# Dense routing logits, one bias product per tile, and a reordered routing tail in a four-layer kernel

### What is the reference?

```python
feat = jnp.einsum('nf,hfo->hno', x, W)
...
out = jnp.einsum('hnm,hmo->hno', alpha, feat) + b[:, None, :]
out = jnp.transpose(out, (1, 0, 2)).reshape(out.shape[1], -1)
return jax.nn.elu(out)
...
router_logits = x_flat @ gate_w.T               # 2048 tokens x 512, 8 experts
top_w, sel = jax.lax.top_k(router_logits, TOPK)
top_w = jax.nn.softmax(top_w, axis=-1)
tw = jnp.zeros((n, E), dtype=x.dtype).at[tok_ids, sel].add(top_w)
```

### What was edited?

The bias: VectorE overwrites row 0 of the low part with the high part's row, the matrix gets ones in its first two rows, and one product per tile adds both parts. The logits of batches 0 to 2 are computed the other way round: the 8 gate columns are the stationary side and all 512 rows of the batch the moving side (4 products), ScalarE copies the 8 x 512 result out of PSUM, and four small transposes bring it back to rows. These steps interleave with the turning of the next batch. Batch 3 keeps the old form. All four counts now follow batch 3's logits; the statistics of batch 3 follow its choice; the softmax weights are scaled once for all tiles, and the token table is made ahead of the weights. In the expert stage TensorE runs ten transposes of the identity between its first transposes and its first product.

```diff
+    def pe_logits_across(self, pe, c):
+        if c == 0:
+            pe.wait_ge(self.gw_ready, 1)
+        else:
+            pe.wait_ge(self.lgT_done, c)
+        pe.wait_ge(self.x_copied[c], TB)
+        for d in range(DC):
+            ins = pe.matmul(self.LG[0:E, :], self.gw_centred[:, d, :], self.x_t[c % 2][:, d, :], start=(d == 0),
+                            stop=(d == DC - 1))
+        ins.then_inc(self.lt_done, 1)
+
+    def act_logits(self, act, c):
+        act.wait_ge(self.lt_done, c + 1)
+        if c >= 1:
+            act.wait_ge(self.lg_done, c)
+        act.copy(self.lgT[:, :], self.LG[0:E, :]).then_inc(self.lgT_done, 1)
+
+    def pe_logits_back(self, pe, c):
+        if c >= 2:
+            pe.wait_ge(self.lg_made, c - 1)
+        pe.wait_ge(self.lgT_done, c + 1)
+        for i in range(TB):
+            ins = pe.transpose(self.LT[c % 2][:, E * i:E * i + E], self.lgT[:, P * i:P * i + P], self.ident[0:E, 0:E])
         ins.then_inc(self.lg_done, 1)
...
-    def dve_scale(self, chain, c):
+    def dve_scale(self, chain):
-        s = slice(TB * c, TB * c + TB)
-        dve.wait_ge(self.exped, c + 1)
+        dve.wait_ge(self.exped, B)
...
     def dve_places(self, chain):
-        for c in range(B - 1):
-            self.dve_scale(chain, c)
...
-                pool.memset(first_raw[0:1, :], 1.0).then_inc(first_made, 1)
+                pool.memset(first_raw[0:2, :], 1.0).then_inc(first_made, 1)
...
-                        pe.wait_ge(b1_lo_done, 1)
+                        pe.wait_ge(b1_lo_done, 2)
...
                     pe.matmul(bank, first[:, :], b1_lo[:, :], start=True, stop=False)
-                    pe.matmul(bank, first[:, :], b1_hi[:, :], start=False, stop=False)
...
-                lo.pe_logits(pe, 0)
+                lo.pe_logits_across(pe, 0)
                 turn_batch(1)
-                lo.pe_logits(pe, 1)
+                lo.pe_logits_back(pe, 0)
+                lo.pe_logits_across(pe, 1)
                 turn_batch(2)
-                lo.pe_logits(pe, 2)
-                rank.pe_count(pe, 0)
+                lo.pe_logits_back(pe, 1)
                 pe.wait_ge(bounds_ready, 1)
...
+                lo.pe_logits_across(pe, 2)
                 turn_batch(3)
+                lo.pe_logits_back(pe, 2)
                 lo.pe_logits(pe, 3)
+                rank.pe_count(pe, 0)
                 for c in range(1, B):
                     rank.pe_count(pe, c)
                 rank.pe_index(pe)
...
                 act.wait_ge(wsum_made, 1)
+                lo.act_logits(act, 0)
                 copy_batch(1)
                 norm_batch(0)
+                lo.act_logits(act, 1)
+                copy_batch(2)
                 rank.act_exp(act, 0)
-                copy_batch(2)
+                lo.act_logits(act, 2)
+                copy_batch(3)
                 norm_batch(1)
                 rank.act_exp(act, 1)
-                copy_batch(3)
                 norm_batch(2)
...
+                dve.wait_ge(b1_lo_done, 1)
+                dve.tensor_copy(b1_lo[0:1, :], b1_hi[0:1, :].bitcast(F32)).then_inc(b1_lo_done, 1)
...
                 for c in range(B):
-                    if c >= 2:
+                    if c == B - 2:
                         stats(c)
-                    if c == B - 1:
                         limits()
                     lo.dve_logits(dve, c)
                     rank.dve_choose(chain, c)
+                stats(B - 1)
                 rank.dve_places(chain)
-                rank.dve_scale(chain, B - 1)
+                rank.dve_scale(chain)
+                rank.dve_tokens(chain)
                 rank.dve_weights(chain)
-                rank.dve_tokens(chain)
...
             turn_rows(0, 1)
+            for _ in range(10):
+                pe.transpose(HB[:, 0:P], ident[:, :], ident[:, :])
             pe.wait_ge(x_lo_done, 1)
             pe.wait_ge(gu_lo, 1)
             product(GATE, 0, slice(0, 1), 0).then_inc(gate_done, 1)
```

More of the change, by code:

```diff
@@ L181, with __init__ @@
     XN, BANKS = 8, 3
-    def __init__(self, sb, sem, outer, dram, x_t, turn_banks, GS, LT):
+    def __init__(self, sb, sem, outer, dram, x_t, turn_banks, GS, LT, LG=None):
         self.dram, self.rt, self.X, self.ident, self.negh = dram, outer["route"], outer["X"], outer["ident"], outer["negh"]
         self.x_t, self.turn_banks, self.GS, self.LT = x_t, turn_banks, GS[:, 0:E], LT
+        self.LG = LG
+        if LG is not None:
+            self.lgT = sb("lgT", [E, N])
+            self.lgT_done, self.lt_done = sem("lgT_done"), sem("lt_done")
         self.gw = sb("gw", [P, DC, E])
@@ L284, in pe_logits @@
         ins.then_inc(self.lg_done, 1)
+    def pe_logits_across(self, pe, c):
[19 more added lines that the diff above has]
+            ins = pe.transpose(self.LT[c % 2][:, E * i:E * i + E], self.lgT[:, P * i:P * i + P], self.ident[0:E, 0:E])
+        ins.then_inc(self.lg_done, 1)
     def dve_logits(self, dve, c):
@@ L345, in __init__ @@
         self.IDX, self.TAB, self.LAST = idx_bank[:, 0:2 * REAL], tab_bank[0:1, 0:P], tab_bank[0:1, P:2 * P]
-        self.const, self.index_made, self.scaled = sem_("const"), sem_("index_made"), sem_("scaled")
+        self.const, self.index_made = sem_("const"), sem_("index_made")
         self.shifted, self.exped, self.kept, self.summed = (sem_(n) for n in ("shifted", "exped", "kept", "summed"))
@@ L427, in pe_count @@
             pe.matmul(self.TOT, self.ones[:, :], self.ksum[:, B, :], start=True, stop=True).then_inc(self.counted, 1)
-    def dve_scale(self, chain, c):
+    def dve_scale(self, chain):
         dve, link = chain.eng, chain.link
-        s = slice(TB * c, TB * c + TB)
-        dve.wait_ge(self.exped, c + 1)
[L434 to L438, removed]
+        dve.wait_ge(self.exped, B)
+        link(dve.tensor_tensor(self.ex[:, :, :], self.keep[:, :, :], self.ex[:, :, :], ALU.mult))
+        link(dve.tensor_reduce(self.den[:, :], self.ex[:, :, :], AX.X, ALU.add))
+        link(dve.reciprocal(self.den[:, :], self.den[:, :]))
+        link(dve.tensor_tensor(self.tw[:, :, :], self.ex[:, :, :], self.den[:, :].unsqueeze(2).broadcast_to([P, T, E]),
+                               ALU.mult))
     def dve_weights(self, chain):
@@ L445, in dve_weights @@
         link(ins)
-        dve.wait_ge(self.scaled, B)
         for at in (self.low, self.high):
@@ L670, in gat_rows @@
         lo = Logits(sb, sem, outer, dram, [c_raw[:, :, :], w_raw[:, 1:, :]], HBANK[0:Logits.BANKS],
-                    FBANK[0], FBANK[1:3])
+                    FBANK[0], FBANK[1:3], FBANK[0])
         rank = Rank(sb, sem, outer, lo, HBANK[3], HBANK[0], HBANK[1], outer["route"]["got"],
```

### Where does the old version spend its time?

One profiled execution on the slowest core, in us unless ns is written; L12 is line 12 of the kernel. 1 busy time (PEld: TensorE's weight loads), 2 busy tenths in 40 slices (PEclk: granted clock), 3 DMA queues, 4 the chain that ended last, 5 costly groups with the idle time before them and its releaser, 6 DMA issues.

```text
span 1031.5 us, 15385 instructions
## 1 busy us (share of the span) xinstructions
PE 967.9 (94%) x4811; PEld 828.7 (80%) x4811; DVE 650.9 (63%) x1449; ACT 392.4 (38%) x698; POOL 332.3 (32%) x417
## 2 busy tenths in 40 slices
PE   4999829999999999979999999999999999999997
PEld 3889818999988888858788888888888888888885
DVE  7988653442342553574897886858858857565446
ACT  4875434453443543342333442432423314222121
POOL 0356024664456753733220310322212310101020
PEclk8997559999999999999999999999999999999999
DMA  8477319886678744376374516563353552645551
GB/s 338 170 145 172 123 53 345 283 295 230 210 281 288 268 152 124 114 250 217 126 234 184 163 59 227 204 215 123 85 191 142 185 168 77 189 141 171 193 151 54
DMA packets 67761, 189.26 MB, mean 183 GB/s; under 512 B 8016, under 2 KB 8144, under 8 KB 66448
## 3 DMA queue, kind: packets, MB, share of 16 engines
q0 software_dynamic: 38064, 117.20, 36.3%
q1 hardware_dynamic: 29600, 70.89, 19.3%
HBM read 140.09 MB, written 50.60 MB: 185 GB/s over the span
## 4 chain that ended last, share of the span: by engine, by line
PE 73%; DVE 6%; issue 2%; DMA 2%; POOL 1%; ACT 1%; DVEq 0%; ACTq 0%; POOLq 0%
PE ps L79 23%; PE ps L81 23%; PE ps L80 23%; PE ps L1738 1%; PE ps L2098 1%; PE ps L1766 1%; DMA moe_rows<-xn_scratch,moe_index 1%; DVE raw L2788 1%; DMA w_scratch<-pre 1%; POOL dn_w_lo L1687 1%; DVE raw L2804 1%; DVE gu_w_lo L1921 1%; DVE logits L2450 0%; DVE f_x_lo L2463 0%; POOL pre L1693 0%
## 5 line engine op out<-in xcount | busy, mean ns | idle before, releaser
L79 PE MATMUL ps<-f_x_lo,f_w 128*128 128x512 f32 (+1 forms) x524 | 202.4, 386 | 3.5 <-DVE raw L1543 1.7
L81 PE MATMUL ps<-f_x_hi,f_w 128*128 128x512 f32 (+1 forms) x524 | 201.7, 385 | 0.0
L80 PE MATMUL ps<-f_x_hi,f_w 128*128 128x512 f32 (+1 forms) x524 | 201.6, 385 | 0.0
L1537 ACT ACTIVATE moe_rows<-ps 128x512 f32<-128x512 f32 x64 | 38.1, 596 | 219.4 <-PE ps L81 219.3
L79 PEld LDWEIGHTS ps<-f_x_lo,f_w 128*128 128x128 f32 x524 | 98.5, 188 | 23.8 <-DVE f_x_lo L2463 2.4
L81 PEld LDWEIGHTS ps<-f_x_hi,f_w 128*128 128x128 f32 x524 | 98.5, 188 | 19.5
L80 PEld LDWEIGHTS ps<-f_x_hi,f_w 128*128 128x128 f32 x524 | 98.6, 188 | 19.2
L79 PE MATMUL ps<-gu_w_lo,m_xT_hi 128*128 (+1 forms) x312 | 105.9, 340 | 7.9 <-issue 5.3
L1543 DVE TENSOR_TENSOR raw<-moe_rows,ps 128x512 f32<-128x512 f32 x64 | 43.9, 685 | 108.9 <-PE ps L81 104.0
L79 PE MATMUL ps<-f_w,kv_c_hi 128*128 128x512 f32 x256 | 101.9, 398 | 2.3 <-DVE x L2823 2.3
L80 PE MATMUL ps<-gu_w_hi,m_xT_lo 128*128 (+1 forms) x312 | 102.1, 327 | 0.0
(11 more groups left out here) (379 smaller groups left out, 2030.7 us busy)
## 6 DMA issues: line engine op xcount, KB each, us to landing
f_w<-w_scratch POOLq DMA_DIRECT2D x48, 1024.0 KB, 6.2
f_w<-w_scratch POOLq DMA_DIRECT2D x48, 512.0 KB, 5.5
w_scratch<-pre POOLq DMA_DIRECT2D x24, 768.0 KB, 5.1
raw<-in_moe_gu SPq DMA_DIRECT2D x32, 352.0 KB, 4.4
y_scratch<-m_y SPq DMA_DIRECT2D x39, 256.0 KB, 3.0
pre_raw<-in_ffn SPq DMA_DIRECT2D x24, 384.0 KB, 6.2
raw<-in_moe_dn SPq DMA_DIRECT2D x24, 256.0 KB, 4.6
x<-in_x SPq DMA_DIRECT2D x4, 1024.0 KB, 11.7
```

The lines of the kernel that those rows point to most:

```text
L79: eng.matmul(out, lhs_hi, rhs_lo, start=start, stop=False)
L80: eng.matmul(out, lhs_lo, rhs_hi, start=False, stop=False)
L81: return eng.matmul(out, lhs_hi, rhs_hi, start=False, stop=stop)
L1537: act.activation(sg[:, k % 2, :], self.gate_bank(n, r), ACT.Silu).then_inc(self.silu, 1)
```

### How fast was the old version?

| what | value |
|---|---|
| time, median of 3 runs | 1032.19 us (1031.95 to 1036.68) |
| time of the profiled execution | 1033.53 us |
| its span | 1031.5 us |
| PE busy in the span | 967.9 us (94%) |
| DVE, ACT, POOL busy | 650.9 us (63%), 392.4 us (38%), 332.3 us (32%) |
| graph layer and routing stage | about the first 145 us of the span |

### Faster or slower?

About level: a run takes 0.37% less time than it did.

The changed kernel takes 1031.32 us (median of 20 runs, 1027.66 to 1037.39); the kernel before, timed beside it, 1036.11 us (20 runs). The medians lie 4.8 us apart; the ratio over these runs is 0.9963 with a 95% interval of 0.9945 to 0.998: 2.1 to 5.7 us less, 3.8 us in the middle. 1031.32 us lies above its range of 1013 to 1027, and would still lie above that range moved up by 3.9 us. The profiled execution took 1032.68 us, its span is 1030.6 us.

The account below looks back on a forecast made before the run. The prediction took TensorE to set the pace where the change acts, with VectorE also busy in the features. Its terms, 2.5 + 7 + 1.5 + 1 = 12 us, came off 1032.2 us to give 1020 us, range 1013 to 1027.

Parts of the forecast that it names:

- The sign: Whole kernel: faster by over 0.5% at chance 0.87, within 0.5% at 0.10, slower at 0.03.
- the routing: Routing stage: dense logits of batches 0 to 2 and what goes with them save 7 us.
- the merged bias: Feature stage: 16 products dropped, 3.5 us on TensorE, counted as only 2.5 us because VectorE is busy too.
- the token table ahead of the weights: Tail of the routing: making the table, then at 137.25 us behind the weights, first gives about 1.5 us.
- the ten transposes: Before the first expert product: they fill an idle of TensorE, and an earlier clock rise may give 1 us.
- the dense form would hold the clock: Routing logits: with the clock held as in the features, about 3 us saved on each of batches 1 and 2.
- an estimate of 3.5 at most: Four long products per batch at full clock: 1.7 us, or 3.5 us if a record costs two feature products.
- the next limit: Routing: VectorE's choosing becomes the limit after the faster logits, so 7 us is taken for this stage.
- The strongest way to the other side: Routing: clock stays at half, long products take 7 us a batch, end near 1035 us; no separate chance given.

### Why was the prediction wrong?

The sign was right, the size was not: 12 us were forecast, 2.1 to 5.7 us measured. The forecast added four terms: 7 us for the routing, 2.5 us for the merged bias, 1.5 us for the token table ahead of the weights, 1 us for the ten transposes. The first three came out smaller, and the fourth isn't shown. It also started from 1032.2 us, a median of three runs, where twenty give 1036.11 us. Of the 11 us by which the changed kernel lies above the 1020 us forecast, 3.9 are of this start; the rest is gain that didn't come. Most of that is lost in two places: 2.4 us of the merged bias became a wait for VectorE's rows, and 2.35 us of the routing were lost to rows that DMAs deliver later and to a count that now stands behind the last logits.

The first expert product, where the expert stage begins, stands at 152.88 and 149.68 us in two traces of the kernel before, at 147.81 us in the changed kernel and at 145.58 us in the changed kernel without its ten transposes, which come behind the routing. The pairs differ by 1.9 to 7.3 us, 4.6 us in the mean, which agrees with the times. What follows is the same in both kernels within its scatter: 878.6 and 886.0 us in two traces of the kernel before, 880.6 to 884.3 us in five traces with changed routing. The amounts below are of the first pair, 152.88 and 147.81 us, where nothing else is said.

**Main cause of the gain.** It comes from the dense logits, by the granted clock. In the changed kernel TensorE keeps full clock from 85 to 105 us; with the narrow logits put back in it the clock falls to 0.77 and from 90 us to 0.50, the first expert product comes at 157.22 us (in the slowest of ten executions) and the ratio to the kernel before is 1.0012 (0.9984 to 1.0039) in place of 0.9963 (0.9945 to 0.998). The forecast said that the dense form would hold the clock and save about 3 us on each of batches 1 and 2. That much was right: 3.59 us a batch, against an estimate of 3.5 at most and 6.83 us in the old form, and batch 3 is turned 7.1 us earlier. Against the second trace of the kernel before it is only 3.6 us, as there the clock was back at 0.84 from 100 to 105 us and batches 1 and 2 took 3.73 and 3.81 us.

**Routing was put at 7 us and gave 4.65 us at the count; this step failed by its end.** The forecast stopped at the logits of batches 1 and 2 and named VectorE's choosing of experts as the next limit. Two other limits were there. TensorE waited 1.73 us for batch 3's rows, whose last DMA GpSimd issues between 95.6 and 97.1 us in all eight traces, before and after: no faster logits start batch 3 ahead of these rows. And the change puts the count of batch 0 behind the last logits, at half clock: from batch 3's turn to the count on VectorE it is 14.0 us in the kernel before, 16.4 us in the changed one. With two counts put into the wait for the rows it was 13.9 us. So 2.4 us of the 7.1 us were given back, by a line of the diff that the forecast hadn't priced. With two traces on each side the gain at the count is 3.9 us in the mean.

**The merged bias was put at 2.5 us and gave 0.13 us at the first logits; this step failed.** The stage does save one 512-column product a tile. The forecast priced it at 5.00/23 = 0.217 us, but a count of 23 in a window takes in products that the window cuts; the starts lie 0.232 us apart (22 steps from 44.80 to 49.91 us in the kernel before), so 16 products are 3.7 us. The Trainium skill, page "TensorE: Matmul & The Clock Gate", Part 1, gives 215.7 ns from start to start for 512 columns at full clock. This case's trace, at a granted clock of 1.00, has 232 ns, and the measurement decides. The saving has no receiver: with the bias part alone, in one execution, the last bias product came 1.8 us earlier and the first logits 0.13 us earlier, after a wait of 1.55 us for VectorE's last rows. The forecast saw that VectorE was busy and only cut 3.5 to 2.5 us; a stage with two engines at their limit has to be asked what starts its next stage, here VectorE's rows and GpSimd's DMAs.

**The token table ahead of the weights was put at 1.5 us and gave 0.74 us; this term was mis-sized.** From the count on VectorE to the table it was 12.44 us before (125.03 to 137.47) and 11.70 us after (120.38 to 132.08). VectorE's copy of the table also needs TensorE's last one-hot products, first in the kernel before, then in the changed kernel:

```profile
135.26 1.20 PE L504 MATMUL ps<-g_bufs 128*128 128x78 bf16 x16 [1.74 <-DVE g_bufs L481]
```

```profile
130.61 1.20 PE L531 MATMUL ps<-g_bufs 128*128 128x78 bf16 x16 [1.75 <-DVE g_bufs L508]
```

They end at 136.46 and 131.81 us, the copy starts at 137.25 and 131.85 us. Only 0.79 us stood between the two before, and 0.04 us are left: putting the table ahead of the weights couldn't give 1.5 us. The scaling, which still stands in front, ends at 131.60 us and so doesn't hold the copy.

**The ten transposes were put at 1 us and gave none in the trace of the changed kernel.** The clock rose 4.86 us behind the first expert product, in the kernel before 5.09 us (157.97 - 152.88). Over four traces with and four without them the second block followed the first 0.9 us sooner in the mean, but by two of the four alone (5.92 and 7.45 us; the other two 8.14 and 8.48 us, without them 8.13 to 8.61 us). That the mean is near the 1 us forecast would be luck; a gain isn't shown.

In the first pair 4.65 us at the count, 0.74 us more at the token table and 0.32 us less from there to the first expert product make up the 5.07 us. These marks follow one another, so they must add up; they show where the gain lies. The strongest way to the other side, a clock that stays at half under the long products, didn't come.

### What carries over to other kernels?

Where TensorE is busy through a stretch at half the granted clock, turning a product round so that its moving side is long can pay even when it is no faster at full clock: 16 products of 8 columns at 6.83 us became 4 of 512 at 3.59 us, and nearly all of it is the clock, since the old form at a granted clock of 0.96 took 3.71 us. Before adding up what faster products save, find what starts the next batch (here rows that DMAs deliver at a time that TensorE doesn't set) and price every small product that the change moves behind the last long one. And one trace of each kernel isn't enough for a change of 0.5%: here the pair's spans differ by 0.9 us, because a gap of 5 us in a later stage, common to both kernels, was missing in one trace.

### What did the runs show of the hardware?

The granted clock in the same code differs between executions: in the kernel before it was 0.50 from 100 to 105 us in one trace and 0.84 in another, both with TensorE busy 5 of 5 us, mostly on 8-column products, and the first expert product moved by 3.2 us. The 512-column products held 1.00 from 85 to 105 us in the changed kernel, though TensorE was busy only 3.27 of 5 us at the end of that stretch. Why the two forms are granted different clocks, and why the narrow one is sometimes granted the higher, wasn't tried.

In the expert stage ScalarE stood idle 6.1 to 6.9 us in six of eight traces, with nothing of its own to wait for that the profile names convincingly (in five it names a DMA of an earlier stage, in one nothing), while GpSimd issued eight gathers; it went on 1.0 to 1.8 us behind the last of them. The gathers alone don't cause it: the first trace of the kernel before has the same eight, from 409.69 to 419.42 us, and no such idle time. What held ScalarE wasn't tried and stays open.
